# A new order of one unit's work on four engines, and the values' rows spread over the partitions group by group

## The chip, the core and the metric

The kernel runs on one NeuronCore of a Trainium2 chip, with float32 inputs. Five engines run their own instruction streams and wait for each other by semaphores: TensorE (PE, its weight loads PEld), VectorE (DVE), ScalarE (ACT), GpSimd (POOL) and SyncE (SP), which only issues transfers. TensorE writes its results to PSUM, from where VectorE and ScalarE read them. The metric is the device time of one execution in microseconds, lower is better.

## The reference, cut to what matters

One transformer layer over 32 sequences of 256 tokens, 128 wide. First gated linear attention with 16 heads, 4 key and 8 value dimensions a head; then a mixture of 8 experts, of which each token uses the best two. Both have a residual sum and a layer norm.

```python
# attention; x is (32, 256, 128)
q = split(x @ Wq, 4);  k = split(x @ Wk * 4 ** -0.5, 4);  v = split(x @ Wv, 8)
log_gate = log_sigmoid(split(x @ Wg1 @ Wg2, 4)) / 16
gate = silu(x @ Wg + bg)
# over the 256 tokens of a sequence, for every head (state is 4 x 8):
state = state * exp(log_gate)[..., None] + k[..., :, None] * v[..., None, :]
o = einsum('bhd,bhde->bhe', q, state)
o = (o - mean(o)) * rsqrt(var(o) + 1e-5)          # over the 8 values of a head
x = layernorm(x + (gate * o) @ Wo)
# experts
logits = x @ gate_w.T;  w, sel = top_k(logits, 2);  w = softmax(w)
y = sum over the two of  w * (silu(x @ w1[e]) @ w2[e])
x = layernorm(x + y)
```

## The kernel before, in words

There are three stages. The **first stage** is the attention, the first layer norm and the routing. It goes through the 8192 tokens in 16 units of 512 tokens (two sequences), tokens along the free dimension. The **second stage** takes 71 tiles of 256 rows, each of one expert, and computes the two matmuls of the expert; the **third** loads both results of every token, adds them up and normalises.

In the first stage a state of 4 x 8 for each of 16 heads makes 512 rows of a scan. They lie as 4 groups (`G`) of 128 partitions. Before the change partition p of group g holds key p // 32, value 2g + (p // 16) % 2 and head p % 16; so the rows are numbered (key, value, head). `projections` holds the weights of keys and queries with their columns in this order, so that TensorE gives 128 rows of which each pair of values has its own copy; the decay's product of weights is copied into `wx` in it. The values come out of their matmul as rows (value, head), 32 for each group, and each row is wanted by four partitions. This is done through memory (`spread_values`, L326): SyncE writes `vs` to `values_at`, waits until it is there (`v_out`), and reads it back with four transfers of 256 KB (L336). Before the change each of the four fills 32 partitions, those of one key, for all four groups, and all count on one semaphore of the buffer, so VectorE's first product with the keys (L904) waits for all four. The units use two buffers of `kv` and of `values_at` in turn.

Each engine has a `body(s, k)` in which the order of its work is written out by hand. In step s it works on up to four units at once: s + 1 is projected and its softplus begun, s is scanned, s - 1 is normalised by head, gated, projected and its two experts are found, and s - 2 gets its layer norm and its places in the experts' rows. Engines are held together by semaphores alone, so a stage that comes late on one engine holds up what stands behind it there. The work of one unit in its order:

- TensorE projects v into `kbank`, ScalarE copies it (`copy_v`), TensorE projects k into the same bank (`keys`, waits for the copy), ScalarE copies it (`copy_k`); q, decay and gate inputs have banks of their own.
- ScalarE makes the softplus of the decay in three (`softplus_in`, `softplus_exp`, `softplus_ln`), VectorE ends the log sigmoid (`log_sigmoid_d`, L897), ScalarE takes the exp (`decay_exp`).
- VectorE, for each of 4 groups: `keys_values` (v times k, L905), `scan` (L913), `product` (times q, L923). TensorE sums the groups (`heads`, L716), centred by head, into `obank`.
- ScalarE squares it (`square`), TensorE sums the squares (`variances`, L724), ScalarE takes ln and exp (`head_root`, L528 and L530), giving `hrs`. VectorE multiplies the gate by it (`head_gate`, L930) and the heads by that (`apply_gate`, L936).
- TensorE adds x (`residual`) and the output projection, which also gives the experts' logits (`project_o`, L740). ScalarE takes the squares of the rows (`squares`), `layer_root` and, a step later, `layer_apply`. VectorE finds the two best experts (`top_two`).
- A step later: `one_hots`, `masks`, `mask_sums` on VectorE, `positions` on TensorE (it writes into `kbank`, so it waits until the next k is copied, L751), `slot_terms` and `slots` on VectorE. `row_fields` and `row_diff` put the expert and the logits' difference beside each row. Then GpSimd scatters the 512 rows twice, with 8 indirect transfers (L429), to their experts' places.

`gates` (silu) needs another table of ScalarE, which is loaded before it and changed back behind it. `steps` (L104) runs the first and last steps one by one and loops over the others. `slots` waits for the scatters of two units before, since `slot` has two buffers.

At the end of the first stage GpSimd is behind with its scatters. The results of the expert tiles are sent back by indirect transfers on GpSimd too (`give_back`, L436), in order behind them. VectorE's `fields` (L1175) for a tile waits until the results of four tiles before have left (`returned`, L1188), and TensorE's next tiles wait for rows and weights that VectorE splits.

## Time and profile before

| | us |
|---|---|
| median of 3 runs (lowest, highest) | 562.37 (561.12, 566.45) |
| the profiled execution, its own time | 563.09 |
| its span, from first to last instruction | 561.2 |

| engine | busy, us | share of the span | instructions |
|---|---|---|---|
| TensorE matmuls (PE) | 472.5 | 84% | 2919 |
| TensorE weight loads (PEld) | 355.4 | 63% | 2920 |
| VectorE (DVE) | 427.5 | 76% | 1319 |
| ScalarE (ACT) | 352.7 | 63% | 886 |
| GpSimd (POOL) | 308.3 | 55% | 296 |

The span in 40 equal slices of 14 us; a digit is the busy share of an engine in tenths (9 is 90% or more), PEclk the clock granted to TensorE in tenths of its full speed, DMA the mean busy share of the 16 DMA engines:

```profile
PE   4588888888888888667979999999999999992892
DVE  0589999999999999986667777777777777770595
ACT  1658888887888888834525555555555555552287
POOL 0000566666666666676766666666666665664021
PEclk9989999999999999976979999999999999997797
DMA  3844666666655554323422222222222222212895
```

The first stage fills the first 17 slices, and VectorE is the busiest in it; the second stage is TensorE's. "Busy" leaves out semaphore waits and the issuing of transfers. Idle time is shown before an instruction with what ended it.

### The profile page before, as it was taken

What the parts mean: (1) busy time and instruction counts of PE and PEld (TensorE: products, weight loads), DVE (VectorE), ACT (ScalarE), POOL (GpSimd) and SP (SyncE); (2) the same over time, 40 slices, a digit from 0 to 9 for tenths busy, and PEclk for the clock granted to TensorE, in tenths of its full rate; (3) what the DMA queues carried; (4) which work ended last, traced back from release to release, by engine and by line L of the source; (5) the groups of instructions that cost most, each with busy time, mean ns of one, the idle gap of its engine ahead of it and who ended that gap; (6) DMA issues with size and microseconds to landing.
All of it is one profiled execution on the core that took longest, in us unless ns stands there. A gap on an engine that the chain in (4) does not pass through costs nothing. (4 is left out here: it accounts for less than half of the span.)

```text
span 561.2 us, 12836 instructions
## 1 busy us (share of the span) xinstructions
PE 472.5 (84%) x2919; PEld 355.4 (63%) x2920; DVE 427.5 (76%) x1319; ACT 352.7 (63%) x886; POOL 308.3 (55%) x296
## 2 busy tenths in 40 slices
PE   4588888888888888667979999999999999992892
PEld 2244434343333344337979999999999999992330
DVE  0589999999999999986667777777777777770595
ACT  1658888887888888834525555555555555552287
POOL 0000566666666666676766666666666665664021
PEclk9989999999999999976979999999999999997797
DMA  3844666666655554323422222222222222212895
GB/s 124 207 105 141 173 190 177 189 172 195 179 149 145 149 144 131 87 67 123 112 71 76 78 79 83 78 76 80 76 77 77 75 77 69 80 47 67 294 358 180
DMA packets 52909, 70.96 MB, mean 126 GB/s; under 512 B 8431, under 2 KB 31092, under 8 KB 52880
## 3 DMA queue, kind: packets, MB, share of 16 engines
q1 hardware_dynamic: 44240, 53.64, 33.6%
q0 software_dynamic: 8640, 17.00, 9.7%
q8 instruction: 10, 0.16, 0.1%
q14 instruction: 19, 0.16, 0.1%
HBM read 44.03 MB, written 27.49 MB: 127 GB/s over the span
## 5 line engine op out<-in xcount | busy, mean ns | idle before, releaser
L429 POOL DMA_INDIRECT expert_rows<-yres,slot x128 | 149.9, 1171 | 125.8 <-issue 95.1
L444 POOL DMA_INDIRECT expert_out<-yo,fdst x142 | 150.2, 1058 | 86.3 <-ACT yo L632 62.4
L832 PE MATMUL ps<-w2s,kv 128*128 x1136 | 140.9, 278 | 0.0
L832 PEld LDWEIGHTS ps<-w2s,kv 128*128 128x128 f32 x1136 | 135.4, 195 | 0.0
L817 PE MATMUL ps<-xb,state_r 128*128 128x256 f32 x852 | 119.3, 290 | 5.5 <-issue 3.3
L817 PEld LDWEIGHTS ps<-xb,state_r 128*128 128x128 f32 x852 | 107.0, 194 | 5.9 <-issue 5.9
L680 PE MATMUL ps<-xs,wx 128*128 128x512 f32 x160 | 82.6, 620 | 25.6 <-ACT vs L492 24.3
L632 ACT ACTIVATE yo<-ps,fw 128x128 f32<-128x128 f32 x142 | 44.5, 365 | 92.7 <-DVE fdst L1190 39.7
L620 ACT ACTIVATE kv<-ps 128x512 f32<-128x512 f32 x142 | 84.9, 598 | 22.3 <-PE ps L817 9.9
L913 DVE TENSOR_TENSOR_SCAN state<-dec,kv 128x512 f32<-128x512 f32 x64 | 75.9, 1209 | 0.0
L716 PE MATMUL ps<-state,others_c 128*128 128x512 f32 x128 | 67.0, 645 | 9.1 <-DVE state L923 8.8
L680 PEld LDWEIGHTS ps<-xs,wx 128*128 128x128 f32 x160 | 28.7, 195 | 63.5 <-ACT vs L492 37.3
L716 PEld LDWEIGHTS ps<-state,others_c 128*128 128x128 f32 x128 | 22.6, 197 | 50.5 <-DVE state L923 39.4
L1063 DVE CAST state_r<-w1s 128x512 fp32r x71 | 30.8, 434 | 29.9 <-issue 22.4
L1065 DVE TENSOR_TENSOR state_r<-w1s,state_r 128x512 fp32r<-128x512 f32 x71 | 49.3, 694 | 2.4
L905 DVE TENSOR_TENSOR kv<-kv,ks 128x512 f32<-128x512 f32 x64 | 42.2, 682 | 3.1 <-DMA kv<-values 3.1
L923 DVE TENSOR_TENSOR state<-qs,state 128x512 f32<-128x512 f32 x64 | 43.8, 687 | 0.2 <-issue 0.2
L1074 DVE CAST xb<-ps 128x256 fp32r<-128x256 f32 x71 | 30.1, 424 | 16.6 <-PE ps L676 15.4
L676 PE MATMUL ps<-setup_c,xl 128*128 128x128 f32 x142 | 27.5, 276 | 6.0 <-DMA xl<-expert_rows 5.2
L1076 DVE TENSOR_TENSOR xb<-ps,xb 128x256 fp32r<-128x256 f32 x71 | 30.1, 424 | 2.4
L740 PE MATMUL ps<-wo_wogw,go 128*128 128x136 f32 x128 | 20.2, 303 | 11.2 <-DVE go L936 11.2
L874 PE MATMUL ps<-state,setup_c 128*128 128x512 f32 x30 | 17.4, 666 | 12.0 <-DMA w1s<-expert_out 11.8
(124 smaller groups left out, 581.8 us busy)
## 6 DMA issues: line engine op xcount, KB each, us to landing
kv<-values SPq DMA_DIRECT2D x64, 256.0 KB, 4.6
xl<-expert_rows SPq DMA_DIRECT2D x71, 131.0 KB, 2.1
xs<-x SPq DMA_DIRECT2D x16, 256.0 KB, 4.5
values<-vs SPq DMA_DIRECT2D x16, 256.0 KB, 2.0
state<-expert_out SPq DMA_DIRECT2D x16, 256.0 KB, 4.6
w1s<-expert_out SPq DMA_DIRECT2D x16, 256.0 KB, 5.0
out<-yres SPq DMA_DIRECT2D x16, 256.0 KB, 3.1
expert_out<-yo,fdst POOLq DMA_INDIRECT x142, 2.3
```

The costliest lines, as they stand in the source:

```text
L429: pool.indirect_dma_start(out=rows, out_offset=bass.IndirectOffsetOnAxis(ap=slot[:, s % 2, m:m + 1], axis=0), in_=yres[:, s * TL + t, :], ...
L444: pool.indirect_dma_start(out=ybuf, out_offset=bass.IndirectOffsetOnAxis(ap=fdst[:, s.of(RB), t:t + 1], axis=0), in_=yo[:, s.of(RB), t, :] ...
L620: nc.scalar.activation(hb[:, s.par, 2 * b:2 * b + 2, :].rearrange("p f t -> p (f t)"), ps[:, 2 * s.par + b, :], ACT.Silu).then_inc(h_sb, 1)
L632: nc.scalar.activation(yo[:, s.of(RB), t, :], ps[:, 5 + s.par, t * D:(t + 1) * D], ACT.Copy, scale=fw[:, s.of(RB), t:t + 1]).then_inc(yo_s ...
L680: nc.tensor.matmul(bank, wx[:, w, :], xs[:, s.of(XB)], start=True, stop=True).then_inc(done, 1)
L716: mm = nc.tensor.matmul(obank, cen[:, g, :], state[:, s.par, g], start=(g == 0), stop=(g == G - 1))
L817: mm = nc.tensor.matmul(ps[:, 2 * s.par + f // 2, (f % 2) * TS:(f % 2 + 1) * TS], wb1[:, s.par, a, f * P:(f + 1) * P], xb[:, s.par, b, :], ...
L832: mm = nc.tensor.matmul(ps[:, 5 + s.par, t * P:(t + 1) * P], hb[:, s.par, f, t * P:(t + 1) * P], w2s[:, bass.ds(e, 1), f, :].rearrange("p ...
L905: v.tensor_tensor(kv[:, s.par, g], kv[:, s.par, g], ks[:, s.par], ALU.mult).then_inc(kv_sb, 1)
L913: v.tensor_tensor_scan(state[:, s.par, g], dec[:, s.par], kv[:, s.par, g], 0.0, ALU.mult, ALU.add).then_inc(scan_sb, 1)
L923: v.tensor_tensor(state[:, s.par, g], qs[:, s.par], state[:, s.par, g], ALU.mult).then_inc(qst_sb, 1)
L1065: v.tensor_tensor(wb1[:, s.par, 1, :], whole, wb1[:, s.par, 0, :].bitcast(F32), ALU.subtract).then_inc(bw_sb, 1)
```

## The change

The stages compute the same in another order, and rows are numbered (value, head, key): partition p of group g now holds value 2g + p // 64, head (p // 4) % 16 and key p % 4. The four partitions that need one row of the values are neighbours, so one transfer fills all 128 partitions of one group, reading each of its 32 rows four times; each group of each buffer has a semaphore of its own, and VectorE waits for a group just before its product. Before `values_at` and `kv` are written again SyncE waits for the keys-times-values of two units before (`kv_sb`), where it waited for their transfers. The projections' columns, the decay's weights and the summing matrices follow the new numbering; the number and size of all instructions and transfers stay. On TensorE, VectorE and ScalarE the order within `body` is new.

```diff
@@ -266,7 +266,7 @@
 
         k_ps, d_ps, q_ps, z_ps, v_ps = (sem(s) for s in ("k_ps", "d_ps", "q_ps", "z_ps", "v_ps"))
         k_sb, q_sb, v_sb = sem("k_sb"), sem("q_sb"), sem("v_sb")
-        v_out, v_in = sem("v_out"), [sem("v_in0"), sem("v_in1")]
+        v_out, v_in = sem("v_out"), [[sem(f"v_in{u}{g}") for g in range(G)] for u in range(2)]
         abs_sb, sexp_sb, sln_sb, lsd_sb, dec_sb, gate_sb = (
             sem(s) for s in ("abs_sb", "sexp_sb", "sln_sb", "lsd_sb", "dec_sb", "gate_sb"))
         kv_sb, scan_sb, qst_sb = sem("kv_sb"), sem("scan_sb"), sem("qst_sb")
@@ -328,12 +328,13 @@
                 if not has(k, 0, UNITS):
                     return
                 sp.wait_ge(v_sb, s.n + 1)
-                wait(sp, v_in[s.par], s.half * (DK * 16))
+                wait(sp, kv_sb, (s.n - 1) * G)
                 sp.dma_start(values_at[s.par], vs[:]).then_inc(v_out, 16)
                 sp.wait_ge(v_out, (s.n + 1) * 16)
                 wait(sp, scan_sb, (s.n - 1) * G)
-                for k in range(DK):
-                    sp.dma_start(kv[k * 2 * H:(k + 1) * 2 * H, s.par], vrows[s.par]).then_inc(v_in[s.par], 16)
+                for g in range(G):
+                    sp.dma_start(kv[:, s.par, g, :], vrows[s.par, :, g].unsqueeze(1).to_broadcast([2 * H, DK, UNIT])
+                                 ).then_inc(v_in[s.par][g], 16)
 
             spread_values(Step(0, 0, XB), 0)
             for k in range(2, XB):
@@ -581,19 +582,19 @@
             def body(s, k):
                 k1, k2, kn = (None,) * 3 if k is None else (k - 1, k - 2, k + 1)
                 decay_exp(s, k)
-                row_fields(s - 2, k2)
                 square(s - 1, k1)
+                copy_v(s + 1, kn)
                 layer_apply(s - 2, k2)
-                copy_v(s + 1, kn)
+                head_root(s - 1, k1)
                 copy_k(s + 1, kn)
-                head_root(s - 1, k1)
                 gates(s, k)
                 softplus_in(s + 1, kn)
+                row_fields(s - 2, k2)
                 squares(s - 1, k1, 2)
                 softplus_exp(s + 1, kn)
+                copy_q(s + 1, kn)
                 softplus_ln(s + 1, kn)
                 squares(s - 1, k1, 0)
-                copy_q(s + 1, kn)
                 layer_root(s - 1, k1)
             steps(act, *SA, body)
 
@@ -779,19 +780,19 @@
             def body(s, k):
                 k1, k2, kn = (None,) * 3 if k is None else (k - 1, k - 2, k + 1)
                 values(s + 1, kn)
-                keys(s + 1, kn)
                 variances(s - 1, k1)
                 queries(s + 1, kn)
+                keys(s + 1, kn)
                 decays(s + 1, kn)
-                residual(s - 1, k1)
                 if k2 == EARLY:
                     pe.wait_ge(carry_sb, EARLY + 1)
                     pe.wait_ge(k_sb, UNITS)
                     nc.tensor.matmul(early_bank, tri_b[:, 1, :], mask[:, EARLY % 2, TL, :], start=True, stop=True)
                 positions(s - 2, k2)
+                residual(s - 1, k1)
                 project_o(s - 1, k1)
+                heads(s, k, 0)
                 gate_inputs(s + 1, kn)
-                heads(s, k, 0)
                 heads(s, k, 1)
                 heads(s, k, 2)
                 heads(s, k, 3)
@@ -887,8 +888,7 @@
             v.tensor_copy(wg1t[:], tbank[0:16, 0:P]).then_inc(setup_dve, 1)
             dve.wait_ge(wdec_ps, 1)
             for j in range(2):
-                v.tensor_copy(wx[:, WD, :].rearrange("p (k j h) -> p k j h", j=2, h=H)[:, :, j, :],
-                              obank[:, 0:HK].rearrange("p (k h) -> p k h", h=H)).then_inc(setup_dve, 1)
+                v.tensor_copy(wx[:, WD, j * HK:(j + 1) * HK], obank[:, 0:HK]).then_inc(setup_dve, 1)
             v.memset(dec[:].rearrange("p u (b l) -> p u b l", l=L)[:, :, :, 0:1], 0.0).then_inc(setup_dve, 1)
             v.memset(eps[:], EPS).then_inc(setup_dve, 1)
             def log_sigmoid_d(s, k):
@@ -901,7 +901,7 @@
                 if has(k, 0, UNITS):
                     if g == 0:
                         dve.wait_ge(k_sb, s.n + 1)
-                        dve.wait_ge(v_in[s.par], (s.half + 1) * (DK * 16))
+                    dve.wait_ge(v_in[s.par][g], (s.half + 1) * 16)
                     v.tensor_tensor(kv[:, s.par, g], kv[:, s.par, g], ks[:, s.par], ALU.mult).then_inc(kv_sb, 1)
 
             def scan(s, k, g):
@@ -1024,31 +1024,31 @@
 
             def body(s, k):
                 k1, k2, kn = (None,) * 3 if k is None else (k - 1, k - 2, k + 1)
-                one_hots(s - 2, k2)
                 log_sigmoid_d(s, k)
                 keys_values(s, k, 0)
+                keys_values(s, k, 1)
+                one_hots(s - 2, k2)
+                keys_values(s, k, 2)
                 row_diff(s - 2, k2)
-                keys_values(s, k, 1)
-                keys_values(s, k, 2)
+                keys_values(s, k, 3)
+                masks(s - 2, k2)
                 scan(s, k, 0)
-                masks(s - 2, k2)
                 scan(s, k, 1)
                 scan(s, k, 2)
                 head_gate(s - 1, k1)
-                keys_values(s, k, 3)
-                apply_gate(s - 1, k1)
-                product(s, k, 0)
-                scan(s, k, 3)
-                product(s, k, 1)
-                top_two(s - 1, k1, 0)
-                product(s, k, 2)
-                top_two(s - 1, k1, 2)
                 mask_sums(s - 2, k2)
                 slot_terms(s - 2, k2)
                 if k2 == EARLY:
                     v.tensor_copy(cnti[:], early_bank).then_inc(early_sb, 1)
+                apply_gate(s - 1, k1)
+                product(s, k, 0)
+                product(s, k, 1)
+                scan(s, k, 3)
+                top_two(s - 1, k1, 0)
+                slots(s - 2, k2)
+                product(s, k, 2)
+                top_two(s - 1, k1, 2)
                 product(s, k, 3)
-                slots(s - 2, k2)
                 logit_diff(s - 1, k1)
             steps(dve, *SA, body)
 
@@ -1260,14 +1260,14 @@
 
     arrays = {
         "x": np.ascontiguousarray(np.asarray(L0_attn_inputs).reshape(UNITS, UNIT, D).transpose(0, 2, 1)),
-        "Wg2": np.ascontiguousarray(np.asarray(L0_attn_Wg2)[:, np.arange(HK).reshape(H, DK).T.reshape(-1)]),
+        "Wg2": np.ascontiguousarray(L0_attn_Wg2),
         "w1": np.ascontiguousarray(L0_ffn_w1),
         "w2": np.ascontiguousarray(L0_ffn_w2),
     }
 
-    head_of_row = np.tile(np.arange(H), 2 * DK)
-    j_of_row = np.tile(np.repeat(np.arange(2), H), DK)
-    of_row = np.arange(HK).reshape(H, 1, DK).repeat(2, 1).transpose(2, 1, 0).reshape(-1)
+    head_of_row = np.tile(np.repeat(np.arange(H), DK), 2)
+    j_of_row = np.repeat(np.arange(2), HK)
+    of_row = np.tile(np.arange(HK), 2)
     by_value = np.arange(D).reshape(H, DV).T.reshape(-1)
     head_of_col, dv_of_col = np.repeat(np.arange(H), DV), np.tile(np.arange(DV), H)
     same_head = head_of_row[:, None, None] == head_of_col[None, None, :]
```

## Rows read from the trace of the kernel before

**Rows 1.** Windows over VectorE: stretch, us, busy (x instructions), clock, DMA share, GB/s

```profile
44.98:59.17 14.19, 13.02 (x35) 1.00 0.52 147
...
216.12:230.36 14.24, 13.08 (x35) 1.00 0.47 131
230.36:243.55 13.19, 12.90 (x36) 0.87 0.11 37
```

**Rows 2.** Groups by line, VectorE: busy, mean ns, idle before and its releaser

```profile
L930 DVE TENSOR_TENSOR gate<-gate,hrs 128x512 f32<-128x512 f32 x16 | 11.0, 690 | 13.3 <-ACT hrs L530 13.3
```

**Rows 3.** Order of time, VectorE, step 14: start, us, instruction, [idle before <-releaser]

```profile
216.12 0.68 DVE L897 SCALAR_TENSOR_TENSOR soft<-ps,soft 128x512 f32<-128x512 f32 x1
216.72 0.68 DVE L905 TENSOR_TENSOR kv<-kv,ks 128x512 f32<-128x512 f32 x1
...
219.82 2.33 DVE L913 TENSOR_TENSOR_SCAN state<-dec,kv 128x512 f32<-128x512 f32 x2
223.03 0.69 DVE L930 TENSOR_TENSOR gate<-gate,hrs 128x512 f32<-128x512 f32 x1 [0.87 <-ACT hrs L530]
```

**Rows 4.** Window of 14 us: busy PE, PEld, DVE, ACT, POOL, then as rows 1

```profile
216.00:230.00 14.00, 11.51 (x45) 5.68 (x45) 12.84 (x33) 11.53 (x28) 9.69 (x8) 1.00 0.48 133
```

**Rows 5.** Order of time, ScalarE, the same step

```profile
216.84 0.63 ACT L501 ACTIVATE dec<-soft 128x510 f32<-128x510 f32 x1 [1.06 <-DVE soft L897]
...
217.95 1.14 ACT L565 ACTIVATE yres<-ps,lrs 128x128 f32<-128x128 f32 x4
218.95 0.62 ACT L492 ACTIVATE vs<-ps 128x512 f32<-128x512 f32 x1
...
221.65 0.69 ACT L528 ACTIVATE hln<-ps,eps 128x512 f32<-128x512 f32 x1 [0.26 <-PE ps L724]
```

**Rows 6.** Order of time, TensorE, the same step

```profile
215.92 1.12 PE L716 MATMUL ps<-state,others_c 128*128 128x512 f32 x2 [0.42 <-DVE state L923]
...
219.62 1.12 PE L680 MATMUL ps<-xs,wx 128*128 128x512 f32 x2 [1.72 <-ACT vs L492]
220.59 1.02 PE L724 MATMUL ps<-osq,others_c 128*128 128x512 f32 x2
```

**Rows 7.** The start; landings: kv's first, kv's fourth, then the first input alone

```profile
14.10 1.76 SPq L336 DMA_DIRECT2D kv<-values  x4
...
20.89 1.90 DVE L905 TENSOR_TENSOR kv<-kv,ks 128x512 f32<-128x512 f32 x3 [3.08 <-DMA kv<-values]
...
30.18 0.69 DVE L897 SCALAR_TENSOR_TENSOR soft<-ps,soft 128x512 f32<-128x512 f32 x1
...
37.82 0.69 DVE L930 TENSOR_TENSOR gate<-gate,hrs 128x512 f32<-128x512 f32 x1 [1.79 <-ACT hrs L530]
...
DMA to landing us min/median/max: 3.2/3.2/3.2
DMA to landing us min/median/max: 4.8/5.1/5.4
DMA to landing us min/median/max: 2.6/2.6/2.6
```

**Rows 8.** Order of time, SyncE and GpSimd, step 14; first and last of 8 scatters

```profile
221.60 3.07 SPq L336 DMA_DIRECT2D kv<-values  x4
...
216.92 1.33 POOL L429 DMA_INDIRECT expert_rows<-yres,slot  x1 [2.43 <-DVE slot L1008]
...
227.78 0.96 POOL L429 DMA_INDIRECT expert_rows<-yres,slot  x1 [0.30 <-issue]
```

**Rows 9.** The second stage's first tiles; then windows over TensorE, as rows 1

```profile
281.23 0.17 DVE L1189 TENSOR_SCALAR fw<-fwd 128x2 f32<-128x2 f32 x1 [3.23 <-DMA expert_out<-yo,fdst]
...
284.83 2.90 PE L817 MATMUL ps<-xb,state_r 128*128 128x256 f32 x12 [3.26 <-issue]
...
284.80:291.00 6.20, 6.17 (x31) 0.55 0.32 96
270.00:281.50 11.50, 10.60 (x93) 1.00 0.37 98
```

## The prediction

> **What bounds the kernel now.** I read first the busy shares of the page, then VectorE by windows, then one unit in order of time on each engine, then the start and the end of the first stage. The change touches the first stage alone, about 17 to 244 us, in which the 16 units are worked through. From unit 2 to unit 15 the first VectorE instruction of a step (L897) goes from 44.98 to 230.36, 13 steps of 14.26 us [rows 1]. Step 15 does the same VectorE work in 13.19 us [rows 1]. The reader is to see what separates them: in an ordinary step VectorE stands 0.87 us before L930, waiting for ScalarE's `hrs`, in 14 steps of the kernel and 13.3 us in all [rows 2, 3]; in step 15, where no unit follows, it doesn't. All other engines have room: in 14 us VectorE is busy 12.84, TensorE 11.51, ScalarE 11.53, GpSimd 9.69 [rows 4], and a VectorE instruction's start-up overlaps its neighbour, so that 12.84 with 0.87 idle is a full engine. So VectorE sets the step, and one wait on it is worth about 1 us a step.
>
> What ends last at that wait is a ring over three engines. In the step that begins at 216.12, the last heads product of the unit before ends on TensorE at 217.04 [rows 6]; ScalarE does the decay (216.84), two instructions more, four layer outputs (217.95, 1.14 us), and only then the copy of v (218.95) [rows 5]. TensorE stands 1.72 us for that copy, does the keys (219.62) and only then the variances (220.59) [rows 6]; ScalarE takes ln at 221.65 and exp at once behind it [rows 5], and L930 starts at 223.03 [rows 3].
>
> **The change, part by part.** Times t are from the step's L897. By the spacings of the rows a 512-wide product takes 0.60 of VectorE (216.12 to 216.72 [rows 3]), a scan 1.13 (two in 2.33 with the start-up [rows 3]), a small one about 0.1.
>
> VectorE: nothing is added or removed. The fourth keys-times-values and the one-hots move ahead of the scans. L930 comes at t = 0.6 + 4 x 0.6 + 0.3 + 3 x 1.13 = 6.7; without waits it would have stood at 6.0 before, and stood at 6.9. Mask sums and slot terms lie between L930 and the gating that reads its result: they cover L930's 0.69 us, at no cost. Gating at 7.5, first product 8.1, last scan 9.4, top two at 10.5, slots 11.2, last product 12.6, next L897 at about 13.3.
>
> TensorE and ScalarE: the last heads product starts at 0.1 rather than at -0.2, since only one small instruction is left between product and L897; with 1.12 us [rows 6] it ends at 1.2. ScalarE: decay 0.8, square 1.3 to 1.9, copy of v 2.1 (the values' matmuls end then). TensorE goes from the values straight to the variances: 2.0 to 3.0. ScalarE does its four layer outputs meanwhile, 2.6 to 3.7, then ln and exp, and has `hrs` at 5.0. It is wanted at 6.7: the wait is gone with 1.7 us to spare. What is late next, each checked: queries and keys run 2.8 to 4.6 (v is copied at 2.8), decays to 5.4; k is copied after exp, to 5.5; the positions wait for that copy, as they share its bank, and end at 6.1, wanted at 7.4. Silu with its table loads is done at 7.4, wanted by the gate inputs at 10.1. The output projection starts behind the gating at 8.3 and ends at 9.5; row fields end at 9.5 as well; both are wanted by top two at 10.5, the thinnest cover, 1.0 us. The softplus ends at 11.6, wanted at 13.3. The layer root ends at 12.6, wanted by the row differences at 13.3 + 2.5. If one cover fails, its excess comes back once in every step.
>
> SyncE: the copy of v is 0.7 earlier, so the transfers of kv start at 4.8 rather than 5.5 (221.60 [rows 8]). The wait for the last but one unit's keys-times-values takes the place of the wait for its transfers; it has been passed some 3 us before, and behind it on the queue stand the values, kv, the weights and x. Cost nothing. The next unit's first group is wanted at 13.9, the last at 15.9. With the slowest landing, 5.4 us [rows 7], the last is there near 12: no wait before, none after.
>
> GpSimd: slots move from behind the last product (about t = 13.0 where no wait stands in the step) to 11.2. Its eight scatters take 11.8 us (216.92 to 228.74 [rows 8]), under 13.3: it waits 2.43 us a unit now [rows 8], and about 1.2 then. It has slots 1.8 us earlier, measured from the end of the stage, where it is behind.
>
> **The terms.** (a) Steps 2 to 14: 13 x 14.26 less 13 x 13.27. The floor is bounded by the idle alone (13 x 0.87 = 11.3) and by step 15 (13 x 1.07 = 13.9); I take 0.99, 12.9 us, since one-hots, slots and sums fall on new neighbours. Step 15 itself gets the one-hots that were ahead of the tail, -0.1.
>
> (b) The start. Now VectorE stands until 20.89 for the four transfers issued from 14.10 [rows 7]. After, the first group alone is needed at 17.7. The first transfer lands after 3.2, the last 5.4 after its issue at 15.4 [rows 7], so at 17.3 and 20.8, 1.2 us apart. If the new ones take the same, the fourth keys-times-values starts at 20.8; behind it come four scans and four products, 7.0 us, and the second L897 starts at 28.4 rather than 30.18: 1.7 us. The nearest row for a transfer of as many bytes to all 128 partitions is an input's: 2.6 us alone [rows 7], 0.6 less. With such ones no group is late: 17.7 + 2.4 + 7.0 = 27.1, a gain of 3.1, which I take. The Trainium skill (SBUF — State Buffer, Door 1: the DMA port swizzle) says that 32 neighbouring partitions reach 8 of 16 ports and all 128 reach 16; by it the gain is the 3.1, by the old transfers' rate 1.7, and the trace agrees with it in the pair 3.2 against 2.6. Step 1 waits 1.79 us before L930 [rows 7], with TensorE slow and now one more projection between its heads; I leave it at that (bounds: gone, or 1 us more).
>
> (c) The end. GpSimd's backlog of scatters holds up the first results' way back; VectorE waits 3.23 us for one of them at 281.23, and TensorE stands 3.26 at 284.83 and then runs at a granted clock of 0.55 for 6.2 us, near its lower level of 1.2 GHz, where the 11.5 us before had 1.00 [rows 9]. 1.8 us earlier slots leave 1.4 of the wait: 1.8 us. The slow stretch costs 6.2 x 0.45 = 2.8 us; TensorE has stood up to 1.7 us in every step [rows 6] with a granted clock of 1.00 [rows 1], so I take it as gone. Bounds: 0 to 3.2, and 0 to 2.8. From there on the page's slices show TensorE at nine tenths or more up to the last loads, which follow its own results, so what is won is kept.
>
> Sum: 12.9 - 0.1 + 3.1 + 1.8 + 2.8 = 20.5. The profiled execution took 563.09 (561.2 and 1.9 around it): 542.6. It lies 0.7 above the median of the runs, 562.37: 541.9, said as **542**.
>
> **The rivals.** *A new, smaller wait.* The rings of ScalarE and TensorE are placed by spacings of another order; if the thin covers (1.0) fail by a third to two thirds of a microsecond, 14 steps give back 4 to 9: 546 to 552. For it: five stages change places at once. Against it: none of the covers is under 1.0.
>
> *GpSimd sets the step.* Its scatters have slots earlier but are not shorter, and VectorE is now always busy. With 0.96 us for most and 1.33 for some [rows 8], and 0.30 between, even eight slow ones take 13.0. At 1.45 each the step is 14.0: 0.7 x 14 = 10 back, 552, and 557 if nothing is left. The Trainium skill (SBUF — State Buffer, SBUF: two separate sides) has VectorE and GpSimd exclude each other at a shared port when VectorE reads two SBUF inputs, as its products and scans do; by it a fuller VectorE lengthens the scatters, toward this case. No row of before separates it from other causes of the 1.33.
>
> *The wait moves with the work.* If some ring through the copy of v is longer than I place it, L930 or the square waits as before; only the start and the end gain: 557 to 564. For it: the last product is now 0.3 nearer to the next step. Against it: 1.7 us to spare.
>
> *Slower: the repeated reads.* Each row of the values is read four times running by one transfer and not once by each of four. If the same addresses in memory, or a spread over fewer of the 16 DMA engines, make one transfer take T rather than 1.2 us, the fourth lands at 6.8 + 4T and the fourth product is due 2.6 into the next step, so the step is at least 4.2 + 4T. Up to T = 2.3 it is hidden; from 2.5 the kernel is slower than before; at 3.5 a step takes 18.2, 14 x 3.9 = 55 us more, 617. For it: no row shows a repeated read. Against it: bytes, row length (2 KB) and count are the same, and the writes spread over four times the partitions.
>
> **The numbers.** Forecast 0.60 (538 to 546, the low clock staying gives 544.7); a smaller wait 0.17; GpSimd 0.06; the wait moves 0.10; slower 0.07. A measurement of this kernel tells about 1% from no change: 557 to 568 is the same. Faster: 0.60 + 0.17 + 0.06 and a little of the moved wait, 0.84. Same: 0.09. Slower: 0.07. The range reaches from the forecast with its upper bounds (all of L930's waits, 3.2 in the end) to the smaller wait's and part of GpSimd's: 538 to 553.
>
> **What would show it.** Right: L897 to L897 of 13.2 to 13.4 us; no idle before L930 from step 2 on; no idle before the first product at 17.7 us, or one before the second to fourth under 3 us in all; TensorE's idle before the variances gone; the scatters' wait about 1.2; landings of kv near 2.6 for the first of four; the stand at tile 6 under 1.5 us and a clock of 1.00 behind it. Wrong: idle before top two (a late projection or row fields), slot terms (positions), L897 (softplus) or the products of keys and values; scatters over 1.4 us; the clock low after tile 6. A step of 14 us or more, whatever ends it, makes the prediction wrong.

## The result and the profile after

The changed kernel takes 544.9 us, median of 4 runs (542.23 to 547.26), against 564.12 (561.12 to 566.45) for the kernel before: a ratio of 0.966, 95% interval 0.959 to 0.974. That is 19.2 us less; the forecast was 542, range 538 to 553. The profiled execution took 542.23 (span 540.4, granted clock 0.963), 20.86 less than the profiled one of before; the prediction's sum for this pair was 20.5.

The groups of VectorE and GpSimd that answer to [rows 2] and [rows 8], from the kernel after (busy, mean ns, idle before and its releaser):

```profile
L930 DVE TENSOR_TENSOR gate<-gate,hrs 128x512 f32<-128x512 f32 x16 | 10.7, 669 | 0.3 <-ACT hrs L531 0.3
L905 DVE TENSOR_TENSOR kv<-kv,ks 128x512 f32<-128x512 f32 x64 | 42.1, 684 | 0.4 <-DMA kv<-values 0.4
L430 POOL DMA_INDIRECT expert_rows<-yres,slot x128 | 164.3, 1284 | 93.8 <-issue 89.5
```

The 13.3 us before L930 are 0.3, all of it in step 1. No other wait of VectorE has come in their place: the 64 keys-times-values wait 0.4 in all. GpSimd's 89.5 us of "issue" are 53.3 before its first scatter, and nearly all of the rest are the 0.30 that stand between any two scatters. The windows over VectorE that answer to [rows 1] (step 14, step 15 with the one-hots behind it):

```profile
200.80:214.00 13.20, 12.91 (x37) 1.00 0.42 141
214.00:227.46 13.46, 13.09 (x38) 0.75 0.13 41
```

A step is 13.20 us: L897 goes from 42.35 to 214.00, 171.65 over 13 steps. VectorE's busy time in one is nearly that of before (12.91 against 13.08), so little has become cheaper; it is the idle time that has gone. One step in order of time, VectorE, then ScalarE, then TensorE, which answer to [rows 3, 5, 6]:

```profile
134.79 0.68 DVE L897 SCALAR_TENSOR_TENSOR soft<-ps,soft 128x512 f32<-128x512 f32 x1
...
138.10 3.45 DVE L913 TENSOR_TENSOR_SCAN state<-dec,kv 128x512 f32<-128x512 f32 x3
141.47 0.67 DVE L930 TENSOR_TENSOR gate<-gate,hrs 128x512 f32<-128x512 f32 x1
```

```profile
136.95 0.60 ACT L493 ACTIVATE vs<-ps 128x512 f32<-128x512 f32 x1 [0.33 <-PE ps L681]
137.44 1.14 ACT L566 ACTIVATE yres<-ps,lrs 128x128 f32 x4
...
139.19 0.63 ACT L531 ACTIVATE hrs<-hln 128x512 f32<-128x512 f32 x1
```

```profile
135.81 1.02 PE L681 MATMUL ps<-xs,wx 128*128 128x512 f32 x2
136.67 1.13 PE L725 MATMUL ps<-osq,others_c 128*128 128x512 f32 x2
137.63 2.74 PE L681 MATMUL ps<-xs,wx 128*128 128x512 f32 x6
140.56 0.18 PE L757 MATMUL ps<-mask,tri_b 128*128 128x32 bf16 x1 [0.19 <-ACT ks L487]
```

The variances run right behind the values' matmuls; `hrs` is there at 139.82, t = 5.03 (forecast 5.0), and L930 starts at t = 6.68 (forecast 6.7). The four layer outputs lie beside the variances instead of ahead of them.

### The profile page after: what moved, and what is told of

Same layout as the page of the kernel before. It is cut to its first block and busy times, and to the rows that moved or that the text cites. A ratio compares the mean times of both kernels' runs of the same rounds, so it can differ in the third digit from the quotient of the medians.

```text
span 540.4 us, 12836 instructions
## 1 busy us (share of the span) xinstructions
PE 472.8 (87%) x2919; PEld 352.6 (65%) x2920; DVE 425.2 (79%) x1319; ACT 352.4 (65%) x886; POOL 322.7 (60%) x296
## 5 line engine op out<-in xcount | busy, mean ns | idle before, releaser
L430 POOL DMA_INDIRECT expert_rows<-yres,slot x128 | 164.3, 1284 | 93.8 <-issue 89.5
L833 PE MATMUL ps<-w2s,kv 128*128 x1136 | 138.4, 275 | 0.0
L833 PEld LDWEIGHTS ps<-w2s,kv 128*128 128x128 f32 x1136 | 133.0, 192 | 0.0
L681 PE MATMUL ps<-xs,wx 128*128 128x512 f32 x160 | 80.4, 621 | 0.7 <-DVE wo_wogw L1023 0.4
L913 DVE TENSOR_TENSOR_SCAN state<-dec,kv 128x512 f32<-128x512 f32 x64 | 74.7, 1208 | 0.0
L717 PE MATMUL ps<-state,others_c 128*128 128x512 f32 x128 | 69.2, 636 | 6.2 <-DVE state L923 5.5
L681 PEld LDWEIGHTS ps<-xs,wx 128*128 128x128 f32 x160 | 31.5, 199 | 41.1 <-issue 38.6
L923 DVE TENSOR_TENSOR state<-qs,state 128x512 f32<-128x512 f32 x64 | 42.1, 680 | 0.2 <-issue 0.2
L1074 DVE CAST xb<-ps 128x256 fp32r<-128x256 f32 x71 | 30.1, 424 | 15.1 <-PE ps L677 14.1
L741 PEld LDWEIGHTS ps<-wo_wogw,go 128*128 128x128 f32 x128 | 17.6, 207 | 21.3 <-DVE go L936 21.3
```

The source lines that it names most:

```text
L430: pool.indirect_dma_start(out=rows, out_offset=bass.IndirectOffsetOnAxis(ap=slot[:, s % 2, m:m + 1], axis=0), in_=yres[:, s * TL + t, :], ...
L681: nc.tensor.matmul(bank, wx[:, w, :], xs[:, s.of(XB)], start=True, stop=True).then_inc(done, 1)
L717: mm = nc.tensor.matmul(obank, cen[:, g, :], state[:, s.par, g], start=(g == 0), stop=(g == G - 1))
L833: mm = nc.tensor.matmul(ps[:, 5 + s.par, t * P:(t + 1) * P], hb[:, s.par, f, t * P:(t + 1) * P], w2s[:, bass.ds(e, 1), f, :].rearrange("p ...
L913: v.tensor_tensor_scan(state[:, s.par, g], dec[:, s.par], kv[:, s.par, g], 0.0, ALU.mult, ALU.add).then_inc(scan_sb, 1)
L923: v.tensor_tensor(state[:, s.par, g], qs[:, s.par], state[:, s.par, g], ALU.mult).then_inc(qst_sb, 1)
```

## The experiments

Each was timed beside the kernel before on the same chip. Ratios are to that kernel, with 95% intervals; the first four ran together (kernel before 564.74), then the next four (564.59), then the last four (564.89). Each has one profiled execution, from which its rows come.

**Transfers alone.** The new numbering, transfers and their semaphores, with the three old orders:

```
-            def body(s, k): ...   # new orders on ScalarE, TensorE, VectorE
+            def body(s, k): ...   # the three orders of before
```

> Numbering of the rows, transfers by group and their semaphores as in the changed kernel; the order of work on TensorE, ScalarE and VectorE as before. Theory (the steps gain by the orders, the transfers matter only in the first unit): step 14.2 to 14.3 us with the 0.9 us wait before the head gate still there, first scan about 3 us earlier, 2 to 4 us faster than before, 0.994 of it. Rival (the transfers are what shortens the step, since VectorE waits for groups or memory in every unit): step below 13.8, at least 8 us faster. Landings of kv: 2.8, 3.5, 4.0, 4.8 us by the changed kernel's trace.

561.9 us, 0.995 (0.992 to 0.998), 2.8 less than the kernel before, as expected. In its profile L930 waits 15.2 us, the steps are 14.18 to 14.33 but for one of 15.61, and the first step on VectorE begins so:

```profile
17.09 0.69 DVE L897 SCALAR_TENSOR_TENSOR soft<-ps,soft 128x512 f32<-128x512 f32 x1 [0.42 <-ACT soft L481]
...
19.68 0.69 DVE L905 TENSOR_TENSOR kv<-kv,ks 128x512 f32<-128x512 f32 x1 [0.63 <-DMA kv<-values]
20.29 3.45 DVE L913 TENSOR_TENSOR_SCAN state<-dec,kv 128x512 f32<-128x512 f32 x3
```

The first scan comes 3.2 us behind L897; before, the first product came 3.8 behind it [rows 7] and the scan at 22.70. The transfers are worth something at the start and nothing in the steps.

**Orders alone.** The three new orders with the old numbering and transfers:

```
-            for g in range(G):  # one group each, every row read four times
+            for k in range(DK): # as before: all groups of one key's rows
```

> The three new orders, with rows, transfers and semaphores as before. Theory: step 13.2 us, no wait before the head gate; the first products wait until 20.9 us as before and the start gains nothing; 16 to 18 us faster than before (0.970). Rival (without groups that come one by one the fourth product, now ahead of the scans, waits in every step): idle of 0.5 us or more before a keys-times-values product in each step, 10 us or less gained.

549.01 us, 0.971 (0.967 to 0.976), 15.7 less than the kernel before. Steps of 13.19 to 13.28, except two of 14.77 and 13.62; the first of these waits 1.47 us for kv, and the one behind it 0.27 before its top two. With all four transfers wanted at once, the keys-times-values wait 5.3 us in all, 3.8 of them at the start.

**TensorE's and ScalarE's orders alone**, all else of before:

```
             def body(s, k): ...   # ScalarE and TensorE: new order
             def body(s, k): ...   # VectorE: old order
```

> New order on TensorE and ScalarE only; VectorE's order and the transfers as before. Theory (the ring from the last heads product to hrs is what was shortened): hrs at 4.7 to 5.0 us of the step, the head gate due at 6.0, no wait, step 13.2 to 13.3 us; the end of the stage as before, since slots come at 13.0; 12 to 14 us faster (0.977). Rival (VectorE's order is needed too): wait before the head gate 0.3 us or more, step 13.6 or more, less than 9 us gained.

551.08 us, four runs from 546.97 to 555.29, 0.979 (0.973 to 0.984). The group of the wait in question:

```profile
L930 DVE TENSOR_TENSOR gate<-gate,hrs 128x512 f32<-128x512 f32 x16 | 10.6, 665 | 1.0 <-ACT hrs L530 1.0
```

Step 2 is 13.62, with 0.33 us of waiting for kv; the others are 13.21 to 13.33, mean 13.26, with VectorE in its old order. So these two engines' orders shorten the step. That it is the copy of v and the variances in them is read from the rows above and not shown by a run of its own.

**VectorE's order alone**, all else of before:

```
             def body(s, k): ...   # ScalarE and TensorE: old order
             def body(s, k): ...   # VectorE: new order
```

> New order on VectorE only; TensorE, ScalarE and the transfers as before. Theory: the head gate is due at 6.7 us of the step, hrs comes at 7.2 (the ring starts 0.3 later, behind the last product), so a wait of 0.5 stays and the step is 13.7 us; slots earlier by about 1.3 us; 8 to 10 us faster (0.984). Rival (filling the wait with other work is enough): no wait, step 13.2, 15 us or more faster. Rival 2 (the ring moves with the last product): wait 0.8 or more, step 14.1, 2 to 4 us faster.

561.53 us, 0.996 (0.993 to 0.998). The step is 14.26, not the 13.7 expected: no shorter than before. On VectorE, then on TensorE:

```profile
166.72 0.69 DVE L930 TENSOR_TENSOR gate<-gate,hrs 128x512 f32<-128x512 f32 x1
168.19 0.22 DVE L998 TENSOR_TENSOR sprod<-oneh,ps 128x64 f32<-128x64 f32 x1 [0.64 <-PE ps L763]
```

```profile
163.32 1.12 PE L680 MATMUL ps<-xs,wx 128*128 128x512 f32 x2 [1.46 <-ACT vs L492]
...
166.85 1.09 PE L732 MATMUL ps<-setup_c,xs 128*128 128x136 f32 x8
167.78 0.18 PE L756 MATMUL ps<-mask,tri_b 128*128 128x32 bf16 x1
```

Here `hrs` is nearly in time, since L930 comes at t = 6.9, but the slot terms, now right behind it, wait 0.64 us here and 8.9 in 14 steps for positions that TensorE does only behind the residual. That wait has taken the other's place. The new TensorE order puts the positions ahead of the residual, and in the kernel after this wait is gone; that this one move is what removes it was not run by itself.

**Slots last.** In the changed kernel:

```
                 top_two(s - 1, k1, 0)
-                slots(s - 2, k2)
...
                 product(s, k, 3)
+                slots(s - 2, k2)
```

> The changed kernel with slots put back behind the last product of the step. Theory (the earlier slots let GpSimd end its backlog earlier, so that the stand at tile 6 went away): scatters end about 1.9 us later from the end of the stage, VectorE waits 2 us or more for returned results and TensorE stands again by tile 6, 1.5 to 4.5 us slower than the changed kernel; step 13.2 unchanged; GpSimd's wait for slots does not change, its last scatter is only recorded longer or shorter. Rival (the later padding and row loads hide it): within 1 us of the changed kernel.

547.04 us, 0.968 (0.961 to 0.975). That is no measured difference to the changed kernel (0.966), where 1.5 to 4.5 us were expected. In the profiled execution (548.39) the steps stay 13.20; the first result goes back at 261.20, 34.2 us behind the end of the first stage, where it is 32.5 in the kernel after, 1.7 less. VectorE, then TensorE:

```profile
264.89 0.17 DVE L1189 TENSOR_SCALAR fw<-fwd 128x2 f32<-128x2 f32 x1 [3.24 <-DMA expert_out<-yo,fdst]
```

```profile
268.50 2.90 PE L818 MATMUL ps<-xb,state_r 128*128 128x256 f32 x12 [3.44 <-issue]
```

These are the wait and the stand of [rows 9] again, and the tile behind them is slow as there (6.2 us). One execution of each doesn't show that the slots bring them: the next kernel has its slots early and stands too.

**Wait for all four transfers** ahead of the first keys-times-values:

```
                     if g == 0:
                         dve.wait_ge(k_sb, s.n + 1)
-                    dve.wait_ge(v_in[s.par][g], (s.half + 1) * 16)
+                        for u in range(G):
+                            dve.wait_ge(v_in[s.par][u], (s.half + 1) * 16)
```

> The changed kernel, but the first product of a unit waits for all four groups. Theory (each group's own wait matters only in the first unit): first product at the fourth landing, about 21.3 us instead of 18.9, first scan 1.8 us later, nothing in the other steps; 1 to 2 us slower than the changed kernel. Rival (the groups arrive just in time in every step): idle before the first product in every step, 5 us or more slower.

548.84 us, 0.972 (0.965 to 0.979), an interval that overlaps that of the changed kernel (0.966).

```profile
20.76 2.50 DVE L906 TENSOR_TENSOR kv<-kv,ks 128x512 f32<-128x512 f32 x4 [2.60 <-DMA kv<-values]
```

The wait is there in the first unit alone; steps 2 to 13 are 13.20. What a semaphore for each group is worth is read from the first scan, since the first L897 itself moves between 16.3 and 18.3 us from execution to execution: the scan starts at 23.18 here and at 22.70 to 24.27 in the four profiled kernels of the old transfers, but at 20.3 to 22.0 in the seven others that have the new ones and leave no work out. So it is worth 1 to 3 us, at the start only. The rest of the difference is the end: this execution waits 3.23 us for a returned result, with slots at their new place. On TensorE and GpSimd:

```profile
271.98 1.30 PE L818 MATMUL ps<-xb,state_r 128*128 128x256 f32 x9 [2.91 <-issue]
```

```profile
244.80 0.96 POOL L430 DMA_INDIRECT expert_rows<-yres,slot  x1 [4.17 <-issue]
```

The second row stands among the last units' scatters; in the kernel after the same idle time is 2.14 us (at 240.76). What makes it 2 us longer here the profile doesn't say, but GpSimd's first result goes back that much later.

**A shorter VectorE.** The fourth group's product and keys-times-values cut to 8 columns, to see what limits the step next:

```
-                    v.tensor_tensor(kv[:, s.par, g], kv[:, s.par, g], ks[:, s.par], ALU.mult).then_inc(kv_sb, 1)
+                    n = 8 if g == 3 else UNIT
+                    v.tensor_tensor(kv[:, s.par, g, 0:n], ... ks[:, s.par, 0:n], ALU.mult).then_inc(kv_sb, 1)
```

> The changed kernel with the fourth group's two products (times keys, times queries) done on 8 of 512 columns, which leaves out part of the computation and takes about 1.06 us of VectorE out of each step. Theory (VectorE alone sets the step): 12.1 to 12.3 us a step, 13 to 15 us faster in the first stage. Rival (GpSimd, which shows no idle time of its own in the changed kernel, sets it too): step 13.2 as before, scatters back to back, nothing gained. Between: ScalarE's or TensorE's ring at 12.5 to 13.

543.97 us, 0.964 (0.959 to 0.968). Steps are 12.2 to 12.3 up to step 9, but for one of 12.68, then 12.5 to 14.1:

```profile
150.94 0.22 DVE L1010 TENSOR_REDUCE slot<-sprod 128x8 int32<-128x64 f32 x1 [0.64 <-DMA expert_rows<-yres,slot]
```

The slots wait for the scatters of two units before. GpSimd's scatters stand back to back from unit 1 to unit 11 and take 13.64 us a unit, more than VectorE's step. The stage ends 9.7 us sooner (217.74), but the first result goes back only 1.8 sooner (258.11): GpSimd keeps the rest.

**Rows ahead of padding.** In the changed kernel SyncE sends eight transfers of padding at the second stage's start, and the next rows (`xl`) stand behind them. Here each of four `xl` goes first, with two paddings behind it:

```
-            for e in range(E): ...padding...
-            steps(sp, RB, RB, FULL, FULL - 1, RB, load_rows)
+            for k in range(RB, 2 * RB):
+                load_rows(Step(1, k - RB, RB), k)
+                for e in (2 * (k - RB), 2 * (k - RB) + 1): ...padding...
+            steps(sp, 2 * RB, 2 * RB, FULL, FULL - 1, RB, load_rows)
```

> The changed kernel with the row loads of tiles 4 to 7 issued before and between the eight padding transfers instead of behind them. Theory (TensorE's stand of 2.27 us at tile 3 and the lower clock behind it come from SyncE's queue, where the loads stand behind 8.6 us of padding): the stand is gone, 2 to 4 us faster than the changed kernel, unless GpSimd's backlog then stops tile 6 for up to 2.3 us. Rival (the backlog takes all of it back): within 1 us.

544.85 us, 0.966 (0.961 to 0.972): nothing won, where 2 to 4 us were expected. TensorE's stand at the fourth tile is gone, and another is back at the seventh:

```profile
267.30 1.61 PE L820 MATMUL ps<-xb,state_r 128*128 128x256 f32 x12 [3.62 <-issue]
```

**Both**: the same, and GpSimd sends the last unit's eight scatters two at a time between the first results on their way back:

```
-            for s in range(UNITS):
+            for s in range(UNITS - 1):
                 scatter(s)
...
-            steps(pool, *SB, give_back)
+            for k in range(2, 2 * RB):
+                give_back(Step(k // RB, k % RB, RB), k)
+                if k < 6:
+                    scatter(UNITS - 1, range(2 * k - 4, 2 * k - 2))
+            steps(pool, 2 * RB, 2 * RB, TILES - 1, TILES + 1, RB, give_back)
```

> The changed kernel with the row loads of tiles 4 to 7 between the padding transfers, and with the last unit's eight scatters on GpSimd put two by two behind the first four tiles' results instead of ahead of them. Theory (at the end of the stage TensorE is held by two things in a row, SyncE's padding and GpSimd's backlog, so either alone gives nothing): neither the stand at tile 3 nor that at tile 6, clock 1.00 from tile 3 on, 3 to 5 us faster than the changed kernel in the same session. Rival (something third holds it, weights or memory): within 1 us.

540.97 us, 5 runs between 540.65 and 541.52, 0.958 (0.955 to 0.961). GpSimd:

```profile
251.18 1.00 POOL L445 DMA_INDIRECT expert_out<-yo,fdst  x1 [1.50 <-ACT yo L637]
```

The first result goes back at 251.18 instead of 259.93, as soon as it is there. TensorE stands neither at the fourth tile nor at the seventh. The gain on the changed kernel, whose time beside this one stands below, is 6.2 us, over the 3 to 5 expected.

**The interleaved scatters alone**, with the padding as in the changed kernel:

```
+            for e in range(E): ...padding...
+            steps(sp, RB, RB, FULL, FULL - 1, RB, load_rows)
```

> The changed kernel with the last unit's scatters behind the first tiles' results, padding as it was. Theory: the stand at tile 3 of about 2.3 us stays with the low clock behind it, the one at tile 6 is gone in every execution and not only in some, 0 to 2 us faster than the changed kernel and with less spread of its times. Rival: no difference, since the changed kernel's profile shows no stand at tile 6.

542.59 us (541.21 to 544.26), 0.961 (0.958 to 0.964). TensorE still stands at the fourth tile, and no longer at the seventh:

```profile
255.23 0.44 PE L679 MATMUL ps<-setup_c,xl 128*128 128x128 f32 x2 [2.00 <-DMA xl<-expert_rows]
```


**The changed kernel again**, beside these:

```
(no edit to the changed kernel)
```

> The changed kernel itself, as the measure of the others on this chip: 0.966 of the kernel before, 542 to 547 us.

547.12 us (544.55 to 550.67), 0.969 (0.966 to 0.973). The version with both edits is 6.2 us faster, timed beside it, with intervals that don't touch, and its runs spread over 0.9 us instead of 6.1. It beats both kernels. The interleaved scatters alone are already 4.5 us faster, again with intervals that don't touch, so the theory that neither edit gives anything alone is wrong for this one. Moving the padding as well gives another 1.6, with intervals that overlap.

**The shorter VectorE on top of both edits**:

```
+                    n = 8 if g == 3 else UNIT   # in keys_values and product
```

> Both edits of the end of the stage together with VectorE's shorter step (the fourth group's two products on 8 of 512 columns, which leaves out part of the computation). Theory (the 10 us that the shorter step won by the end of the stage were lost to GpSimd's backlog): without the last unit's scatters in the way 6 to 9 us faster than the same edits with the whole step; GpSimd sets the step from about the tenth on, 12.9 us. Rival (they were lost elsewhere): within 2 us of it.

539.28 us, 0.956 (0.952 to 0.961): 1.7 less than with both edits alone, with intervals that overlap, where 6 to 9 were expected. VectorE, then TensorE:

```profile
227.19 0.22 DVE L1014 TENSOR_REDUCE slot<-sprod 128x8 int32<-128x64 f32 x1 [3.81 <-DMA expert_rows<-yres,slot]
```

```profile
230.34 0.66 PE L681 MATMUL ps<-setup_c,xl 128*128 128x128 f32 x2 [6.14 <-DMA xl<-expert_rows]
```

The expectation failed, because giving results back sooner removes only one of the places where GpSimd is late. Slots still wait for its scatters, and the second stage's first rows too.

## Why the prediction was right, and where it was not

The mechanism of the steps was the predicted one. With TensorE's and ScalarE's orders alone they fall to 13.26; with the transfers alone they stay at 14.25. Transfers alone (2.8 us) and the three orders alone (15.7) add up to 18.5, where the whole change gave 19.2 and, repeated, 17.8. The other terms came near in part by errors that cancel.

**(a) The steps.** Forecast 12.9, measured 185.38 - 171.65 = 13.73: 1.06 a step, near the 1.07 of step 15, not the 0.99 taken. The allowance for new neighbours wasn't needed. Step 15 costs 0.27 more, forecast 0.1.

**(b) The start.** Forecast 3.1, measured 44.98 - 42.35 = 2.63, but not in the place foreseen. The 3.1 (bounds 1.7 and 3.1) were for the second L897, forecast at 27.1 to 28.4 instead of 30.18. It came at 28.73, 1.45 sooner, less than the lower bound. SyncE and VectorE in order of time, then the landings of these four (min, median, max):

```profile
14.52 2.54 SPq L336 DMA_DIRECT2D kv<-values  x4
...
21.25 0.69 DVE L905 TENSOR_TENSOR kv<-kv,ks 128x512 f32<-128x512 f32 x1 [0.44 <-DMA kv<-values]
```

```profile
DMA to landing us min/median/max: 2.8/3.8/4.8
```

The prediction joined the faster landing to the issue times of before. But the four begin 0.42 later than before (14.10) and take SyncE 2.54 us instead of 1.76 [rows 7], so the fourth lands at 21.2, later than before (20.8), and VectorE waits 0.44 for it. The gain is left to what VectorE does ahead of it: three products are done by then. The first lands after 2.8 us (forecast 2.6, before 3.2), the fourth after 4.8 (before 5.4). The first unit doesn't show that the new ones are faster: with the transfers alone the first takes 3.3 and the fourth 5.5. Over all units they land sooner: 3.5 us in the median and 3.2 to 3.8 in the other kernels with them, against 4.6 to 4.8 with the old ones. The Trainium skill's rule on the ports (SBUF — State Buffer, Door 1: the DMA port swizzle) has the same sign: a transfer over all 128 partitions lands sooner than one over 32. The 1.1 us between the medians are less than the factor of two in the ports.

The other 1.18 us come from step 1, which is 13.62 instead of 14.80, as its wait before L930 fell from 1.79 to 0.25. The prediction left that wait at 1.79, though it is the same ring as in the other steps. So one term fell 1.65 short and another, put at nothing, gave 1.18: that their sum is near the forecast is luck. This execution also reaches its first L897 at 18.32 instead of 17.12, behind a set-up product of TensorE that comes as much later. The changed kernel's repeat has it at 16.64 and its second one at 28.10, so the start moves by some tenths between executions, and one pair doesn't fix it better.

**(c) The end.** Forecast 1.8 + 2.8 = 4.6, measured 20.86 - 16.09 (the stage ends at 227.46, before at 243.55, both at the one-hots behind the last step) = 4.77, but by another road. TensorE's tiles of the kernel before, then of the kernel after, from the fourth on, and one row of VectorE and two of SyncE:

```profile
271.18 1.62 PE L817 MATMUL ps<-xb,state_r 128*128 128x256 f32 x12
...
290.82 1.40 PE L817 MATMUL ps<-xb,state_r 128*128 128x256 f32 x10
```

```profile
255.10 0.69 PE L677 MATMUL ps<-setup_c,xl 128*128 128x128 f32 x2 [2.27 <-DMA xl<-expert_rows]
255.44 2.91 PE L818 MATMUL ps<-xb,state_r 128*128 128x256 f32 x12
260.11 1.62 PE L818 MATMUL ps<-xb,state_r 128*128 128x256 f32 x12
...
266.99 1.61 PE L818 MATMUL ps<-xb,state_r 128*128 128x256 f32 x12
270.35 1.63 PE L818 MATMUL ps<-xb,state_r 128*128 128x256 f32 x12
```

```profile
263.61 0.17 DVE L1189 TENSOR_SCALAR fw<-fwd 128x2 f32<-128x2 f32 x1 [0.46 <-DMA expert_out<-yo,fdst]
```

```profile
242.84 8.62 SPq L372 DMA_DIRECT2D expert_rows<-padrow  x8
252.76 7.38 SPq L362 DMA_DIRECT2D xl<-expert_rows  x4
```

From the end of the stage the seventh tile starts after 41.28 before (284.83) and 39.53 now: 1.75, the 1.8 of the forecast. But TensorE's stand of 3.26 there is gone altogether (the wait for the returned result fell from 3.23 to 0.46), and 1.64 of it was lost three tiles earlier: the rows' loads stand behind the padding, TensorE stands 2.27 us for them, the fourth tile starts 0.35 later by this count, and takes 4.67 instead of 3.38, at a mean granted clock between the two levels:

```profile
254.90:261.00 6.10, 5.90 (x39) 5.91 (x40) 3.82 (x13) 1.90 (x5) 4.81 (x5) 0.73 0.41 103
```

From the seventh tile to the eighth it is 3.36 us instead of 5.99: 2.63 of the 2.8 foreseen. I had not seen the padding as what is late next. Two errors cancel in this execution: the stand at the seventh tile fell by more than forecast, and the padding took that back. In others they don't: with slots last, and with the wait for all four transfers, the stand at the seventh tile is back. The changed kernel's runs spread over 5 us (6.1 when repeated), which falls to 3 with the scatters out of the way and to 0.9 with the padding too. The median lies 2.9 above the forecast while the profiled execution, the fastest of the four, lies on it. That fits a stand at the seventh tile that comes in some runs, as GpSimd's idle time of 2.14 or 4.17 us among its scatters would bring; the unprofiled runs can't show it.

**The rival GpSimd.** The prediction had the eight scatters at 11.8 us and 1.2 to wait. Now, a unit's eighth scatter, the next unit's first and longest, and its eighth:

```profile
199.22 1.14 POOL L430 DMA_INDIRECT expert_rows<-yres,slot  x1 [0.31 <-DVE slot L1008]
200.67 0.97 POOL L430 DMA_INDIRECT expert_rows<-yres,slot  x1 [0.30 <-issue]
...
209.89 2.22 POOL L430 DMA_INDIRECT expert_rows<-yres,slot  x1 [0.30 <-issue]
212.42 1.14 POOL L430 DMA_INDIRECT expert_rows<-yres,slot  x1 [0.30 <-DVE slot L1008]
```

From one eighth to the next it is 13.20 us, the whole step, and no scatter from unit 1 to the end of the stage stands more than 0.31 behind the one ahead of it. A unit's slots are ready 1.74 us before its first scatter (198.93 and 200.67); in the kernel before, where GpSimd stood waiting for them, it was 0.93. So the forecast wait of 1.2 us is gone: the mean of a scatter is 1284 ns, before 1171, and the room is zero. The rival still doesn't set the step here, since VectorE waits nowhere for a scatter. It was given 0.06 and deserved more. With VectorE's step at 12.24, GpSimd took 13.64 us a unit, and of the 9.7 us won by the end of the first stage the medians show about one, within their intervals.

**The other rivals** fell by their own signs. The repeated reads land in 3.5 us in the median, no later than the old ones. No thin cover failed: slot terms wait 0.6 us in all 16 units, L897 0.4, both small. The prediction named TensorE's positions as a cover, but gave VectorE's move no price of its own: alone it yields 0.4% and none of the steps.

## What to carry to other kernels

Where several engines' orders change together, follow the ring of the last wait through all of them: here new orders on TensorE and ScalarE alone gave 1.0 us a step, and the third engine's order alone only moved the wait to its next supplier. When a step gets shorter, redo the sum of each queue that was under it with the durations that its operations show beside their new neighbours, and with the gaps between them: GpSimd was busy 10.8 of 13.2 us, and with its eight gaps of 0.30 it was full. A queue with nothing left carries its backlog into the next stage. And look at where a queue's bulk work (late scatters, padding) stands ahead of something small that the next stage needs: moving the scatters gave another 4.5 us, moving both 6.2.

## What the runs showed of the hardware

An indirect scatter's time on GpSimd depends on what VectorE does beside it. From 60 to 214 us of the kernel after, the 36 that lie more than 0.6 us beside a scan take 1.54 to 2.22 us, 1.89 in the mean; those beside keys times values alone take 0.97 to 0.98, and 24 beside products 0.95 to 1.15. There is a pattern in when the long ones end: all 36 end 0.76 to 0.77 us after the end of a scan, as if they were held until it and then went on. In the kernel before, the 11 of 1.8 to 2.03 us and the nine of 1.36 end 0.76 to 0.77 after a scan too; the eight that lie a full us beside scans and take only 0.96 started 0.15 before a scan's end and end 0.81 after it. So it matters where in a scan a scatter starts, not only that it lies beside one. The scan is not all: in the kernel before, those beside keys times values take 1.33, and with the orders alone or VectorE's order alone a few of 1.9 have no such end. The same scatters are long with slots last. The Trainium skill (SBUF — State Buffer, SBUF: two separate sides) has every VectorE operation with two SBUF inputs and a GpSimd operation that reads SBUF exclude each other at a shared port; the prediction gave this rule without its second condition. Scans and products here both have two, and in the kernel after only the scans lengthen a scatter by much. A kernel that separates the causes wasn't run, so the cause stays open.

A transfer over all 128 partitions whose source rows are read four times takes SyncE 0.60 us to issue, against 0.43 for one over 32 partitions that reads each row once, and lands no later. Which of the two differences makes the issue longer wasn't run.
